# Turning the attention's values by DMA transposes in place of TensorE transposes

### What is the reference?

```python
x = x + L0_attn(layernorm(x))      # gated recurrence over time: three sigmoid/tanh projections, a scan, W_out
h = rmsnorm(layernorm(x), gamma1)
q = (h @ Wq + bq).reshape(b, t, 16, 64)
kv = ((h @ Wdown + bdown) @ Wup + bup).reshape(b, t, 16, 128)
k, v = split(kv, 2, axis=-1)
att = softmax(einsum('bthd,btgd->bthg', q, k) / 8)   # of the 16 heads of ONE token among themselves
out = einsum('bthg,btgd->bthd', att, v)
u = layernorm(x) + out @ Wo + bo                     # the layer's own input is normalised x
gate = softmax(rmsnorm(u, gamma2) @ Wg + bg)         # 8 experts, all of them used
x = x + u + einsum('btd,edf,bte->btf', rmsnorm(u, gamma2), We, gate)
```

### What does the change do?

The two value transposes leave every attention step, and the VectorE copy of the bank shrinks from 768 to 512 columns. After the values of a tile are written, SyncE issues four DMA transposes of 128 x 1024 from `vt` into `vT`, the idle half of the scan buffer. TensorE waits for one of them at steps 0, 4, 8 and 12, and takes the turned values from `vT`. In SyncE's queue the four stand behind weight load `m0 + 14` and ahead of the expert loads of the attention; in the first tile they stand behind the load of `x` for the third tile.

```diff
-    ptv = [F2[:, 1536 + i * 768:1536 + (i + 1) * 768] for i in range(2)]
+    ptv = [F2[:, 1536 + i * 512:1536 + (i + 1) * 512] for i in range(2)]
...
     vt = R3[:, 0:2048].bitcast(BF16)
+    vT = R3[:, 2048:4096].bitcast(BF16)
...
+        def vtrans(t):
+            sync.wait_ge(a_vv, t * 8 + 8)
+            sync.wait_ge(v_vd, t * 8 + 8)
+            for b in range(4):
+                sync.dma_start(out=vT[:, b * 1024:(b + 1) * 1024].rearrange("p (k n) -> p k n", n=128),
+                               in_=vt[:, b * 1024:(b + 1) * 1024], transpose=True).then_inc(s_vT[b], 16)
...
         load_x(2)
+        vtrans(0)
         for i in range(NE):
             load_e(i)
...
             load_m(m0 + 14)
+            vtrans(t)
             ec(t, A_S0 + A_ATT + A_WO)
...
-                if j == 0:
-                    pe.wait_ge(a_vv, t * 8 + 8)
-                    pe.wait_ge(v_vd, t * 8 + 8)
...
-                for p in range(2):
-                    pe.transpose(bb[:, 512 + p * 128:512 + (p + 1) * 128],
-                                 vt[:, (2 * j + p) * 128:(2 * j + p + 1) * 128], idb[:, :])
...
+                if j % 4 == 0:
+                    pe.wait_ge(s_vT[j // 4], 16 * (t + 1))
                 pe.wait_ge(v_ptv, t * 16 + j + 1)
...
-                                   ptv[j % 2][:, 512 + (g // 2) * 128:512 + (g // 2 + 1) * 128],
+                                   vT[:, (2 * j + g // 2) * 128:(2 * j + g // 2 + 1) * 128],
                                    ptv[j % 2][:, g * 128:(g + 1) * 128], start=True, stop=True)
...
-                v.tensor_copy(ptv[j % 2][:, :], bkb[2 + j % 2][:, 0:768]).then_inc(v_ptv, 1)
+                v.tensor_copy(ptv[j % 2][:, :], bkb[2 + j % 2][:, 0:512]).then_inc(v_ptv, 1)
```

More of the change, by code:

```diff
@@ L151, in build_program @@
     s_t1, s_t2, s_wd, g_wd = sem("s_t1"), sem("s_t2"), sem("s_wd"), sem("g_wd")
+    s_vT = [sem(f"s_vT{i}") for i in range(4)]
     def opair(j, hl, r):
```

### Where does the old version spend its time?

The page is one execution under the profiler, slowest core; times in us unless marked ns, Lnnn a source line. Parts: engine busy times, 40 slices in busy tenths (PEclk is TensorE's granted clock), DMA queues, the critical chain, the costliest instruction groups (busy, mean ns, idle before and its releaser), DMA issues.

```text
span 1950.4 us, 31199 instructions; the slowest of 8 cores (1940.5 to 1950.6 us)
## 1 busy us (share of the span) xinstructions
PE 1847.7 (95%) x10105; PEld 894.7 (46%) x10304; DVE 1276.7 (65%) x2229; ACT 813.6 (42%) x2233; POOL 220.7 (11%) x213
## 2 busy tenths in 40 slices
PE   4998569999999999999999999999999999999999
PEld 2443334544445544454444544454444544445444
DVE  2758658863678646886468746786467864587644
ACT  3446455521355343553435434444335534263200
POOL 4631211200002000120001100020000200011000
PEclk9999868999999999999999999999999999999999
DMA  8996974766363565436544384544745364633443
GB/s 277 342 334 132 131 136 120 189 168 237 130 186 118 155 233 166 137 131 193 196 151 152 109 259 151 158 146 123 246 166 151 117 191 158 170 109 130 143 153 136
DMA packets 98250, 332.97 MB, mean 171 GB/s; under 512 B 56480, under 2 KB 56480, under 8 KB 65056
## 3 DMA queue, kind: packets, MB, share of 16 engines
q1 hardware_dynamic: 92864, 284.04, 45.0%
q0 software_dynamic: 5232, 46.94, 10.7%
HBM read 303.97 MB, written 48.23 MB: 181 GB/s over the span
## 4 chain that ended last, share of the span: by engine, by line
PE 86%; DVE 4%; issue 4%; ACT 2%; DMA 2%; SPq 1%; DVEq 1%; POOL 1%; ACTq 0%; POOLq 0%
PE bank L395 42%; PE bank L454 15%; PE bank L436 5%; PE bank L540 5%; PE bank L638 5%; PE bank L486 5%; PE bank L619 2%; PE bank L576 2%; PE bank L606 1%; SPq L269 1%; PE bank L561 1%; PE bank L603 1%; DVE F L983 1%; PE bank L653 1%; DMA xs<-wall 1%
## 5 line engine op out<-in xcount | busy, mean ns | idle before, releaser
L395 PE MATMUL bank<-we,h2T 128*128 128x512 bf16 x3974 | 922.8, 379 | 9.6 <-DVE gat L1177 1.7
L950 DVE SCALAR_TENSOR_TENSOR xs<-bank,gat,xs 128x512 f32<-128x512 f32 x512 | 384.0, 750 | 351.6 <-PE bank L395 350.8
L395 PEld LDWEIGHTS bank<-we,h2T 128*128 128x128 bf16 x4096 | 387.0, 98 | 427.2 <-issue 11.1
L323 POOL TENSOR_TENSOR F<-F,sml 128x512 bf16<-128x512 bf16 x128 | 132.9, 1039 | 1415.4 <-DVE sml L1072 1415.4
L454 PE MATMUL bank<-F,wm 128*128 128x512 bf16 x1253 | 277.7, 380 | 4.2 <-ACT R L753 2.7
L835 ACT ACTIVATE F<-bank,sml 128x128 bf16<-128x128 f32 x512 | 181.2, 367 | 99.2 <-DVE sml L1064 98.2
L454 PEld LDWEIGHTS bank<-F,wm 128*128 128x128 bf16 x1280 | 125.4, 98 | 154.9 <-issue 5.3
L753 ACT ACTIVATE R<-bank,cpfs 128x512 f32<-128x512 f32 x64 | 43.9, 686 | 156.2 <-DVE F L983 122.5
L826 ACT ACTIVATE F<-bank 64x128 bf16<-64x128 f32 x224 | 61.2, 273 | 111.7 <-PE bank L619 109.5
L991 DVE SCALAR_TENSOR_TENSOR R<-R 128x512 f32<-128x512 f32 x64 | 48.0, 749 | 89.9 <-ACT R L759 89.9
L1045 DVE TENSOR_SCALAR kt<-bank,cphs 64x512 bf16<-64x512 f32 x128 | 89.6, 738 | 25.5 <-PE bank L561 23.1
(11 more groups left out here) (131 smaller groups left out, 1878.4 us busy)
## 6 DMA issues: line engine op xcount, KB each, us to landing
we<-wscr SPq DMA_DIRECT2D x128, 1024.0 KB, 5.8
wm<-wscr SPq DMA_DIRECT2D x84, 1024.0 KB, 5.4
wscr<-wall POOLq DMA_DIRECT2D x16, 1024.0 KB, 13.6
out<-xs SPq DMA_DIRECT2D x32, 512.0 KB, 7.8
xs<-wall POOLq DMA_DIRECT2D x14, 1024.0 KB, 9.8
xs<-x SPq DMA_DIRECT2D x7, 2048.0 KB, 8.7
we<-wall POOLq DMA_DIRECT2D x14, 1024.0 KB, 10.3
wscr<-wm SPq DMA_DIRECT2D x6, 1024.0 KB, 19.3
```

The source lines that it names most:

```text
L323: gp.tensor_tensor(pb[j % 3][:, :].rearrange("p (g n) -> p g n", n=128), pb[j % 3][:, :].rearrange("p (g n) -> p g n", n=128), sml[:, RS + ...
L395: mm = pe.matmul(b[:, :], hT[:, kc * 512 + tb * 128:kc * 512 + (tb + 1) * 128], we[ui % NE][:, kc * 512:(kc + 1) * 512], start=(kc == 0), ...
L950: v.scalar_tensor_tensor(dst, bk[6 + k % 2][:, :], gat[(t - 1) % 2][:, tb * 8 + e:tb * 8 + e + 1], dst, OP.mult, OP.add).then_inc(v_ec, 1)
```

### How fast was the old version?

| what | value |
|---|---|
| time, median of 3 runs | 1953.08 us (1952.2 to 1954.05) |
| profiled execution, an extra one beside those: span of its slowest core | 1950.4 us |
| spans of all 8 cores | 1940.5 to 1950.6 us |
| TensorE busy | 1847.7 us, 95% |
| VectorE busy | 1276.7 us, 65% |
| ScalarE busy | 813.6 us, 42% |
| TensorE's share of the chain that ended last | 86% |
| expert weight loads | 128 of 1024 KB, median 5.8 us from issue to landing |
| expert matmuls | 3974, 922.8 us busy |
| DMA busy, slice of 195 to 244 us (attention of the first tile) | 9 tenths |
| DMA busy, slices of tiles 3 to 8 | 3 to 8 tenths |

### What happened to the run time?

Run time went up by 1.3%.

The change made the kernel slower. The changed kernel took 1984.39 us (median of four runs, 1971.17, 1983.38, 1985.4 and 2290.62 us) against 1952.64 us for the kernel before on the same chip; the ratio, without the last of them, is 1.0134, with a 95% interval of 1.01 to 1.0168.

What follows compares the result with a forecast made beforehand. The prediction took TensorE to bound the attention from the second tile on, and summed 1953 - 12.3 (transposes) - 2 (shorter copy) + 3 (first-tile waiting) + 5 (late expert loads) = about 1947 us, range 1936 to 1963.

Steps and rivals of the forecast that it cites:

- the one for the first tile: First tile: TensorE waits for the turned values beside DMA engines 0.9 busy, put at 3 us of loss.
- the slower case: Transposes issue more slowly behind the weight load, about 2.6 us each: stall near 4 us a tile, 24 us, 1966 us.
- the waits for expert weights: Late expert loads behind the transposes on SyncE's queue stall matmuls about 0.8 us in each of six tiles, 5 us.
- The saving: Value transposes leave TensorE in seven tiles from the second on: 112 x 0.11 = 12.3 us saved.
- The shorter copy: First tile: TensorE's wait for the VectorE copy shrinks by perhaps 0.15 us over some 15 steps, 2 us saved.

### Why was the prediction wrong?

- **Main cause.** In the first tile GpSimd casts expert weights by DMA, in packets of 32 KB that took 4.36 to 4.65 us in the median on the eight cores before the change. The new transposes go through the same engines in packets of 256 bytes, and TensorE waits for them: 5 to 10 us on most cores, and 27.2, 45.5 and 59.5 us on three, of which the last sets the time. With the casts moved out of that attention the transposes landed in 3.4 us and the wait was 0 on all cores (the kernel took 2014.69 us, since the casts then stood in the way of the second tile's transposes and weights); with the same casts cut into 2 KB packets the longest wait was 12.7 us and the time 1955.56 us; with the first tile alone back on TensorE the kernel took 1947.42 us, 0.9961 (0.9946 to 0.9976) of the time before. On the slowest core, in the 48 us from 242 us on that lie in its longest wait, 205 of 995 transpose packets took over 1 us; every one of these ended within 0.3 us after a cast packet did, and they took 2.45 us in the median where a cast packet took 2.43 us. The Trainium skill's page "DMA: Bandwidth & Descriptors", section "Queues, rings and completion order", says that a DMA engine goes round between its queues one whole packet at a time. These times agree with it; those of a core that waited 7.4 us do not show it, where 4009 small packets passed beside 80 cast packets and only 30 took over 1 us. On the three cores with long waits the casts were slowed too (up to 36.2 us for one packet, 64 GB/s in place of 122 on the slowest). What starts this mutual hold-up on some cores and not on others stays open.
- **The step that failed** is the one for the first tile: "the DMA engines are 0.9 busy there, and the first turned values are wanted about 8 us after the last value is written; I put 3 us of waiting on this." It put a small, unreasoned number on the one transfer with a close deadline, beside DMA engines that were nearly full. The wait was 5.0 to 59.5 us, and on the slowest core the first attention grew by 52.7 us. Rows of the profile before had hinted at it: in that stretch the three 1 MB expert loads took 44.3 us to land in the median on core 0, against 5.1 us over its whole execution.
- **The range and the slower case.** The way to a slower result was looked for in the wrong tiles. The range ended at 1963 us. The case named was transposes that SyncE issues slowly in tiles three to eight, at 24 us in all and 1966 us. There SyncE issued the four in 5.37 us on core 0 and 7.04 us on core 6, where 7.00 us had been assumed, and the waits for expert weights were 0 to 4.6 us a core, 2.2 us in the mean, where 5 us had been put. The mechanism was there, of about half the size, and it did not decide. That its 1966 us lie nearer to the measured time is chance, for it named another tile and another wait.
- **The saving** was right where nothing waits: 112 x 0.11 = 12.3 us forecast, 1.7 us in each of seven attentions measured, 11.7 us on the slowest core. With the late expert loads counted in, attentions two to eight of the kernel with its first tile on TensorE gave 8.8 us in the mean.
- **The shorter copy** in the first tile was put at 2 us, as a shorter wait of TensorE for it. With the casts out of the way the first attention was 1.3 to 3.0 us shorter, 2.0 us in the mean, and the copy took 0.42 us instead of 0.56, over some 15 steps 2.1 us. So the size held. The waits for the copy did not shrink, though: they were 28.6 to 29.6 us a core against 28.1 to 28.6 before, which fits that TensorE, without its two transposes, comes to them that much sooner.
- **The metric.** Five of eight cores ended within the old range of 1940 to 1950 us. A wait that comes by chance on some cores costs its full length, because the slowest core is timed. The prediction reckoned with one typical core.
- **On transposes in themselves.** The Trainium skill's page "Advanced Engine Details and Errata", section "X-Bar Transpose (TRN2)", has transposing DMAs as fast as plain ones. Without casts 256 KB landed in 3.4 us here, and no run has a plain copy without casts to set beside it. Beside the casts plain copies made TensorE wait up to 14.2 us and transposes up to 59.5 us, and there the measurement decides. Whether the turning does it or the eight times as many packets was not separated.

### What carries over to other kernels?

Before work moves from a compute engine to a DMA, look at what else runs on the DMA engines at the moment of its deadline, and take the landing times of that very stretch, not the median of the execution. One tile at the start, where weights are still being converted, can behave quite unlike the steady ones; the gain of seven tiles (12 us) was lost several times over in the first. Where large casting DMAs are in flight, keep short-deadline transfers away from them, or cut the casts up so that their packets are short. Of what was tried here only the first gained over the kernel before, by leaving the one tile beside the casts on TensorE (1947.42 us); with the short packets the waits of up to 12.7 us remained.

### What did the runs show that I had not expected?

- Beside casts in 32 KB packets, the four 256 KB transposes of one core landed in 13.0 us (median) and those of another in 55.8 us, in the same execution. Which core it hits changes from run to run.
- On the cores with the long waits the casting DMAs were slowed as well: between 195 and 290 us they landed in 64.7 us in the median on core 5, against 15.3 us before the change, and the core's DMA engines moved 64 GB/s in place of 122.
- A SyncE instruction that issues a transpose can itself be held: 58.6 us at most in the first tile on core 5, so that the first expert loads left at 272.85 us instead of 235.65 us on core 1.
- Splitting a DRAM to DRAM cast by columns into four cut its packets from 32 KB to 2 KB, by sixteen and not by four.
